# One chunk in place of two: sixteen tiles of attention and routing, then all 23 expert units in one tail

## The chip, the core and the metric

The kernel runs on one core of one Trainium2 chip. The metric is the device time of one execution in microseconds. The times below are of whole executions; the trace is of one profiled execution, and its span is somewhat shorter than that execution's own time. PE is TensorE, DVE is VectorE, ACT is ScalarE, POOL is GpSimd, SP is SyncE.

## What is computed

Two sublayers on `x` of 8 x 256 rows of 128 numbers. First cross-attention with 16 heads of 8 over 64 context rows of the same batch entry; each head keeps its 32 largest scores of 64 and takes the softmax over them. Then a mixture of eight experts, each row going to the one expert with the largest router probability. Both come in through a tanh gate.

```python
x = x + tanh(g_xattn[0]) * xattn(layernorm(x), ctx)      # top 32 of 64 keys per head
x = x + tanh(g_ffn[0]) * ffn(layernorm(x))

def ffn(x):                                              # eight experts, F = 512
    probs = softmax(x @ w_router)                        # (rows, 8)
    sel = argmax(probs); wgt = probs[sel]
    for e in range(8):
        h = relu(x @ w1[e] + b1[e])
        y = h @ w2[e] + b2[e]
        out = out + where(sel == e, wgt, 0)[:, None] * y
    return out
```

All biases are nonzero, and everything is in float32.

## The kernel before

The 2048 rows are sixteen tiles of 128 rows. The order of work on each engine is written out by hand in functions of the same name on each engine (`step`, `drain`), and semaphores tie them.

**The loop.** `step(k)` does three things at once: the search of tile k on DVE (the 16 largest of each half by `MAX8`, with POOL taking out the first eight), the attention of tile k - 1, and the router of tile k - 2. On PE a step holds `probabilities` (transposes of the scores with a mask of the dropped ones), `own_rows` and `logits` of the router, `scores` of tile k + 1, `values`, `rank` (the row's place among those of its expert: one small matmul for each tile of the chunk so far), `context_rows`, `output` and `count_dropped`. The count says whether exactly half of the scores were dropped; ACT squares its error (`count_squared`) and DVE reads it into a register and branches to a slow search (`drop_exactly`) if it is not zero (`check_ties`). `keep_warm(n, bank)` issues n matmuls of 512 columns whose result nobody reads; the numbers `IDLE_...` say how many stand where.

**Chunks and units.** The tiles are in two chunks, of ten and of six (`SIZES`). When a chunk's last tile is routed, `dispatch` works out on DVE how its rows fill blocks of 128 rows of one expert each. `scatter(k)` on POOL writes the normalised rows of tile k to their slots in a buffer in HBM, `xs`. A unit is one block with its expert's weights: a chunk of s tiles has s + 7 units, so there are 17 and 13, 30 in all. For a unit SP loads the block's rows (65 KB, `load_rows`) and the expert's weights (578 KB, `load_weights`, into a ring of nine slots); PE transposes the rows, makes the hidden layer in four matmuls (`unit_hidden`), ACT applies bias and ReLU, PE makes the product in four more (`unit_products`), ACT or DVE scales it by the row's share (`unit_out`), and POOL adds it to the output in HBM by an indirect DMA (`place`). Each matmul of float32 operands shows as two rows of the trace.

**Where units run.** The 17 units of chunk 0 run beside the steps 13, 14 and 15 and in the drain, as `BESIDE` says: three, three and two in the steps, nine in the drain. The drain finishes attention and router of the last two tiles. The 13 units of chunk 1 follow in a tail. Its first three row blocks are loaded from ACT's queue, the others by SP. `AHEAD` is how many units' weights SP issues ahead of the wait for the scatters.

**The PSUM banks that the change touches.** `ps_att` holds attention's values, context and output of a tile; `ps_rou` the router's transposed rows, logits, ranks and totals.

Of the kernel before, what the change touches and what calls it, by code (L numbers as in the profile page):

```python
# [38 lines left out]
SIZES = (10, 6)  # L39
# [11 lines left out]
AHEAD = (2, 2)  # L51
# [14 lines left out]
IDLE_STEP, IDLE_COUNTED = 7, 7  # L66
IDLE_LOAD = 10

BESIDE = {13: 3, 14: 3, 15: 2, 16: 4, 17: 4, 18: 1}
# [31 lines left out]
def build(nc, t):  # L101
    ctx = ExitStack()
    with ctx:
# [122 lines left out]
        ps_c, ps_o, ps_count = ps_att[:, 144:272], ps_att[:, 272:400], ps_att[0:1, 400:402]  # L226
# [78 lines left out]
        def _(sp):  # L305
# [50 lines left out]
            for k in range(STARTS[1]):  # L356
                store_own(k)
            first, last = [[Unit(n) for n in range(UNIT0[ch], UNIT0[ch + 1])] for ch in range(CHUNKS)]
            sp.wait_ge(blocks_ready, 1)
            for u in first[:AHEAD[0]]:  # L360
                load_weights(u)
            rows_landed(0)
            for u in first[:AHEAD[0]]:
                load_rows(u)
            for u in first[AHEAD[0]:RING]:
                load_rows(u)
                load_weights(u)
            for u in first[RING:]:
                load_rows(u)
            for u in first[RING - 1:]:  # L370
                if u.n >= RING:
                    load_weights(u)
                for k in OWN_AFTER.get(u.n, ()):
                    store_own(k)
            sp.wait_ge(blocks_ready, 2)
            for u in last[:AHEAD[1]]:
                load_weights(u)
            rows_landed(1)
            for u in last[AHEAD[1]:]:
# [8 lines left out]
        def _(pool):  # L388
# [102 lines left out]
            def drain():  # L491
                late = beside(TILES) + beside(TILES + 1) + beside(TILES + 2)
                for left in beside(TILES - 1)[1:]:
                    place(left)
                rsqrt_second(TILES - 1)
                scatter(TILES - 2)
                place(late[0])
                scatter(TILES - 1)
                for u in late[1:]:
                    place(u)  # L500
# [15 lines left out]
        def _(act):  # L516
# [142 lines left out]
            def step(k):  # L659
# [50 lines left out]
            def load_rows(u):  # L710
                left = Unit(u.n - ROWS)
                act.wait_ge(stored[left.turn], 16 * (left.turns + 1))
# [3 lines left out]
            def drain():  # L716
                a, r = TILES - 1, TILES - 2
                u, v, w = beside(TILES), beside(TILES + 1), beside(TILES + 2)
                exponentials(a)
                unit_hidden(u[0])  # L720
# [705 lines left out]
```

## Time and profile before

| | us |
|---|---|
| three executions | 298.68, 295.24, 292.69 |
| their median | 295.24 |
| the profiled execution's own time | 290.57 |
| its span | 288.6 |
| busy in the span: PE, DVE, ACT, POOL | 258.2, 224.9, 158.7, 152.8 |

The profiled execution is at the low end of the times. A sum made on its trace is compared with 290.57 and then carried to the median. The sixteen drop masks (`drop`, one a step) start from 23.7 to 221.6 and are used as marks of the steps.

### The profile page before, as it was taken

To read this page: it belongs to the slowest core of one execution; us is meant where nothing else is said; L and a number is where in the kernel's file an instruction comes from. 1 tells how busy PE (TensorE), PEld (TensorE's weight loads), DVE (VectorE), ACT (ScalarE), POOL (GpSimd) and SP (SyncE) were. 2 spreads that over 40 slices of the span, in tenths; PEclk is the share of its full clock that TensorE was granted. 3 is DMA by queue.
4 is the path that set the end of the run, shared out by engine and by line. 5 is a ranking of instruction groups with operands and counts; after the bars stand their busy time and mean duration, and the time that the engine had idled before them with its cause. 6 is when DMAs were issued, how large, how long until landed. Compare 5 with 4: busy or idle time off the path is not lost.

```text
span 288.6 us, 7251 instructions
## 1 busy us (share of the span) xinstructions
PE 258.2 (89%) x1948; PEld 189.6 (66%) x1970; DVE 224.9 (78%) x1452; ACT 158.7 (55%) x509; POOL 152.8 (53%) x140
## 2 busy tenths in 40 slices
PE   6575999899999999999999999999999799879980
PEld 3252756566574757566575747589978698869980
DVE  4898999989999999999989999989998026224430
ACT  2553459556545344665444343478783578447750
POOL 5755424534443534435443525347886604888883
PEclk9999999999999999999999989999997999999997
DMA  6899800000000000000000006787396521899920
GB/s 203 320 383 379 284 11 5 18 4 20 18 3 18 5 19 1 21 1 22 18 3 19 3 10 202 253 249 198 72 304 228 116 93 17 260 335 370 300 27 0
DMA packets 20063, 34.75 MB, mean 120 GB/s; under 512 B 4400, under 2 KB 13360, under 8 KB 20016
## 3 DMA queue, kind: packets, MB, share of 16 engines
q1 hardware_dynamic: 14320, 31.51, 32.8%
q0 software_dynamic: 4832, 2.13, 4.9%
q10 hardware_dynamic: 864, 0.59, 0.7%
q8 instruction: 16, 0.26, 0.4%
q14 instruction: 31, 0.25, 0.3%
HBM read 21.60 MB, written 13.53 MB: 122 GB/s over the span
## 4 chain that ended last, share of the span: by engine, by line
PE 55%; issue 15%; DVE 11%; ACT 7%; DMA 5%; POOL 3%; POOLq 1%; ACTq 1%; SPq 0%; DVEq 0%
PE ps_p L1072 22%; PE ps_att L1226 8%; DVE ranks L828 5%; PE ps_p L1196 5%; POOL out L453 3%; PE ps_h L1140 3%; PE ps_p L1197 2%; DMA x_all<-in_x 2%; PE ps_yx L1146 2%; PE ps_rou L1219 2%; DMA xs_ring<-xs 2%; PE ps_att L1237 2%; ACT h_t L563 1%; PE ps_h L1072 1%; ACT xn_t L606 1%
## 5 line engine op out<-in xcount | busy, mean ns | idle before, releaser
L1072 PE MATMUL ps_p<-warm_bf 128*128 128x512 bf16 x322 | 78.5, 384 | 1.3 <-issue 0.6
L472 POOL TENSOR_TENSOR rest<-pairs,top_mark 128x512 f32<-128x512 f32 x32 | 37.8, 1181 | 40.9 <-DVE top_mark L836 40.9
L828 DVE MAX8 ranks<-pairs 128x8 f32<-128x32 f32 x512 | 50.5, 174 | 5.1 <-issue 4.5
L453 POOL DMA_INDIRECT out<-y_sb,xs_ring x30 | 46.9, 1563 | 12.4 <-issue 10.1
L1072 PEld LDWEIGHTS ps_p<-warm_bf 128*128 128x128 bf16 x336 | 31.2, 99 | 31.6 <-issue 1.2
L828 DVE MAX8 ranks<-rest 128x8 f32<-128x32 f32 x512 | 50.5, 177 | 0.2 <-issue 0.2
L464 POOL TENSOR_TENSOR z_sb<-s_sb,row_max 128x1024 f32<-128x1024 f32 x16 | 30.4, 1901 | 17.8 <-DVE chosen L928 17.8
L444 POOL DMA_INDIRECT xs<-rows,slot_now x16 | 16.5, 1034 | 43.2 <-ACT rows L644 29.6
L602 ACT ACTIVATE p_t<-ps_p 128x1024 f32<-128x1024 f32 x16 | 16.4, 1024 | 35.0 <-PE ps_p L1197 35.0
L1226 PEld LDWEIGHTS ps_att<-vb,p_t 128*128 128x128 f32 x256 | 30.5, 192 | 1.7 <-ACT p_t L602 0.4
L1226 PE MATMUL ps_att<-vb,p_t 128*128 128x18 f32 x256 | 29.8, 259 | 0.2 <-ACT p_t L602 0.2
L563 ACT ACTIVATE h_t<-ps_h,w_ring 128x128 f32<-128x128 f32 x76 | 21.7, 369 | 11.6 <-PE ps_h L1140 9.6
L1196 PE MATMUL ps_p<-const,z_sb 128*128 128x128 f32 x128 | 23.7, 279 | 2.4 <-DVEq L860 1.9
L836 DVE SCALAR_TENSOR_TENSOR top_mark<-pairs,ranks 128x512 bf16<-128x512 f32 x32 | 22.1, 692 | 1.1
L1197 PE MATMUL ps_p<-drop_id,drop 128*128 128x128 bf16 x128 | 22.7, 219 | 0.0
L1196 PEld LDWEIGHTS ps_p<-const,z_sb 128*128 128x128 f32 x128 | 18.0, 141 | 6.0 <-DVEq L860 2.4
L621 ACT ACTIVATE c_t<-ps_att 128x128 f32<-128x128 f32 x16 | 4.4, 277 | 30.6 <-PE ps_att L1231 30.6
L1140 PE MATMUL ps_h<-xs_t,w_ring 128*128 128x128 f32 x152 | 20.4, 277 | 0.0
L1146 PE MATMUL ps_yx<-w_ring,h_t 128*128 128x128 f32 x128 | 18.6, 290 | 1.3 <-ACT h_t L563 0.8
L977 DVE SCALAR_TENSOR_TENSOR drop<-s_sb,limit 128x1024 bf16<-128x1024 f32 x16 | 19.5, 1220 | 0.0
L1140 PEld LDWEIGHTS ps_h<-xs_t,w_ring 128*128 128x128 f32 x152 | 18.6, 192 | 0.1
L1113 PE MATMUL ps_s<-kb,q_t 64*128 64x256 f32 x128 | 18.2, 402 | 0.3 <-ACT q_t L541 0.2
(159 smaller groups left out, 501.5 us busy)
## 6 DMA issues: line engine op xcount, KB each, us to landing
w_ring<-in_w SPq DMA_DIRECT2D x30, 578.0 KB, 5.4
xs<-blank SPq DMA_DIRECT2D x1, 5200.0 KB, 16.4
xs<-blank SPq DMA_DIRECT2D x1, 3120.0 KB, 25.4
xs_ring<-xs SPq DMA_DIRECT2D x27, 65.0 KB, 3.4
out<-x SPq DMA_DIRECT2D x16, 64.0 KB, 1.6
xs<-blank SPq DMA_DIRECT2D x2, 455.0 KB, 20.8
x_all<-in_x SPq DMA_DIRECT2D x1, 768.0 KB, 6.5
out<-y_sb,xs_ring POOLq DMA_INDIRECT x30, 5.6
```

What stands on the lines that cost most here:

```text
L453: nc.gpsimd.indirect_dma_start(t["out"], bass.IndirectOffsetOnAxis(xs_ring[:, u.row_slot, PLACE:PLACE + 1].bitcast(U32), 0), y_sb[:, u.tur ...
L464: nc.gpsimd.tensor_tensor(z_sb[:, par].rearrange("p j (h n) -> p (j h) n", h=2), s_sb[:, par], row_max[:, par].unsqueeze(2).to_broadcast([ ...
L472: nc.gpsimd.tensor_tensor(rest[:, rows, :], pairs[:, par, rows, :], top_mark[:, rows, :], ALU.subtract).then_inc(removed, 1)
L563: last = nc.scalar.activation(h_t[:, u.par, c, :], bank[:, c, :], ACT.Relu, bias=w_ring[:, u.slot, 2 * F + c:2 * F + c + 1])
L828: last = nc.vector.max(ranks[:, g, 8 * r:8 * r + 8], src[:, g, :])
L836: nc.vector.scalar_tensor_tensor(top_mark[:, rows, :], pairs[:, k % 2, rows, :], 0.0, ranks[:, rows, 7:8].to_broadcast([P, HEADS, HN]), AL ...
L1072: nc.tensor.matmul(bank, warm_bf[:, 0:P], warm_bf[:], start=True, stop=True)
L1140: last = nc.tensor.matmul(bank[:, c, :], w_ring[:, u.slot, c * P:c * P + P], rows_t, start=True, stop=True)
L1146: last = nc.tensor.matmul(y, h_t[:, u.par, c, :], w_ring[:, u.slot, F + c * D:F + c * D + D], start=(c == 0), stop=end and c == FC - 1)
L1196: nc.tensor.matmul(ps_p[:, j, :], z_sb[:, par, j, :], ident, start=True, stop=False, is_transpose=True)
L1197: last = nc.tensor.matmul(ps_p[:, j, :], drop[:, par, 2 * j:2 * j + 2, :].rearrange("p h n -> p (h n)"), drop_id[:], start=False, stop=True)
L1226: last = nc.tensor.matmul(ps_pv[:, j, :], p_t[:, j, :], vb[:, k // 2, j, :], start=True, stop=True)
```

## The change

The two chunks become one of sixteen tiles with 23 units. No unit stands beside a step or in the drain: all 23 run in the tail. SP stores the own part of all sixteen tiles first, then loads one unit's weights, waits for all scatters and loads the rest. The number of warm-up matmuls behind the count goes from 7 to 3 in each step; the drain gets warm-up matmuls where units stood. The count's result moves from `ps_att` to `ps_rou`, and its wait from the previous tile's `x1` to the rank of the tile before that. In the last step the logits come behind the place of a unit, which is empty now, and in the last two ACT squares the count ahead of its other work.

```diff
-SIZES = (10, 6)
+SIZES = (16,)
-AHEAD = (2, 2)
+AHEAD = (1,)
-IDLE_STEP, IDLE_COUNTED = 7, 7
+IDLE_STEP, IDLE_COUNTED = 7, 3
+IDLE_OWN, IDLE_ROUTE, IDLE_ROWS = 10, 3, 20
-BESIDE = {13: 3, 14: 3, 15: 2, 16: 4, 17: 4, 18: 1}
+BESIDE = {}
...
-        ps_c, ps_o, ps_count = ps_att[:, 144:272], ps_att[:, 272:400], ps_att[0:1, 400:402]
+        ps_c, ps_o = ps_att[:, 144:272], ps_att[:, 272:400]
+        ps_count = ps_rou[0:1, P + 3 * E_N:P + 3 * E_N + 2]
...
-            for k in range(STARTS[1]):
+            for k in range(TILES):
                 store_own(k)
...
-                if has(k, 1):
-                    own_values(k - 1)
                 if k == TILES - 1:
                     count_squared(k)
                 if has(k, 1):
+                    own_values(k - 1)
                     own_variance(k - 1)
...
             def count_dropped(k):
                 pe.wait_ge(drop_ready, k + 1)
-                if k >= 1:
-                    pe.wait_ge(x1_ready, k)
+                if k >= 2:
+                    pe.wait_ge(rank_read, k - 1)
...
-                if rou:
+                if rou and has(k, -1):
                     logits(r)
                 beside_hidden(k, 1)
+                if rou and not has(k, -1):
+                    logits(r)
```

The drain of PE is now this; those of ACT, DVE and POOL are the old ones without their units, but that ACT normalises the last tile but one ahead of the exponentials:

```diff
+                probabilities(a, IDLE_DROP[0])
+                own_rows(r)
+                logits(r)
+                keep_warm(IDLE_EXP, ps_h1[:])
                 values(a)
+                rank(r)
+                keep_warm(IDLE_CN, first_p)
                 context_rows(a)
+                keep_warm(IDLE_CT, first_p)
                 output(a)
+                keep_warm(IDLE_OWN, first_p)
                 own_rows(a)
+                keep_warm(IDLE_EXP, ps_h1[:])
                 logits(a)
+                keep_warm(IDLE_ROUTE, ps_h1[:])
                 rank(a)
+                keep_warm(IDLE_ROWS, ps_h1[:])
```

PE at the end of a plain step, from the output of tile k - 1 to the transposes of the next step. Before:

```order
L1239 MATMUL ps_att<-x_all,const 128x128
L1072 MATMUL ps_p<-warm_bf 128x512 x7
L1205 MATMUL ps_att<-ones_col,count 1x1
L1206 MATMUL ps_att<-removed_weight,count 1x1
L1207 MATMUL ps_att<-removed_weight,count 1x1
L1072 MATMUL ps_p<-warm_bf 128x512 x15
L1196 MATMUL ps_p<-const,z_sb 128x128
```

The same place now:

```order
L1185 MATMUL ps_att<-x_all,const 128x128
L1014 MATMUL ps_p<-warm_bf 128x512 x7
L1151 MATMUL ps_rou<-ones_col,count 1x1
L1152 MATMUL ps_rou<-removed_weight,count 1x1
L1153 MATMUL ps_rou<-removed_weight,count 1x1
L1014 MATMUL ps_p<-warm_bf 128x512 x11
L1138 MATMUL ps_p<-const,z_sb 128x128
```

Between the count and the transposes stand 11 warm-up matmuls in place of 15, and the count writes another bank.

PE in the drain, from the logits of the last tile to the first rows of a unit of the tail (L1127 and L1069 transpose a unit's rows; `ps_h` and `ps_s` take hidden layers, `ps_yx` and `ps_s` products). Before:

```order
L1219 MATMUL ps_rou<-wr,xn_t 128x8
L1140 MATMUL ps_s<-xs_t,w_ring 128x128 x4
L1177 MATMUL ps_rou<-chosen,ones_bf 128x8 x6
L1178 MATMUL ps_rou<-base,first_row_bf 128x8
L1180 MATMUL ps_rou<-chosen,ones_bf 128x8 x5
L1181 MATMUL ps_rou<-chosen,before 128x8
L1146 MATMUL ps_yx<-w_ring,h_t 128x128 x4
L1140 MATMUL ps_h<-xs_t,w_ring 128x128 x4
...
L1146 MATMUL ps_s<-w_ring,h_t 128x128 x4
L1072 MATMUL ps_att<-warm_bf 128x512 x4
L1127 MATMUL ps_p<-const,xs_ring 128x128 x2
```

The same place now:

```order
L1165 MATMUL ps_rou<-wr,xn_t 128x8
L1014 MATMUL ps_h<-warm_bf 128x512 x3
L1119 MATMUL ps_rou<-chosen,ones_bf 128x8 x16
L1120 MATMUL ps_rou<-base,first_row_bf 128x8
L1122 MATMUL ps_rou<-chosen,ones_bf 128x8 x15
L1123 MATMUL ps_rou<-chosen,before 128x8
L1014 MATMUL ps_h<-warm_bf 128x512 x20
L1069 MATMUL ps_p<-const,xs_ring 128x128 x2
```

The units between the last router work and the tail are gone, with 20 warm-up matmuls in their place, and the last rank and total are 33 small matmuls in place of 13. At the drain's start, the 7 and 3 of the last step and the 8 of `probabilities` now stand in one row of 18.

POOL at the end of the program (`rstd` is the power for the layernorm, `xs` a scatter, `out` a placement). Before:

```order
L432 TENSOR_TENSOR rstd<-var_eps,half_neg 128x1
L453 DMA out<-y_sb,xs_ring 2048x128
L432 TENSOR_TENSOR rstd<-var_eps,half_neg 128x1
L444 DMA xs<-rows,slot_now 7040x130
L453 DMA out<-y_sb,xs_ring 2048x128
L444 DMA xs<-rows,slot_now 7040x130
L453 DMA out<-y_sb,xs_ring 2048x128 x21
```

Now:

```order
L430 DMA xs<-rows,slot_now 17280x130
L418 TENSOR_TENSOR rstd<-var_eps,half_neg 128x1
L458 TENSOR_TENSOR rest<-pairs,top_mark 128x512 x2
L450 TENSOR_TENSOR z_sb<-s_sb,row_max 128x1024
L430 DMA xs<-rows,slot_now 17280x130
L418 TENSOR_TENSOR rstd<-var_eps,half_neg 128x1 x2
L430 DMA xs<-rows,slot_now 17280x130 x2
L439 DMA out<-y_sb,xs_ring 2048x128 x23
```

The placement that stood between the last two scatters is gone, and all placements follow the last scatter.

## Rows read from the trace of the kernel before

**Rows 1.** The page's first line.

```profile
span 288.6 us, 7251 instructions
```

**Rows 2.** Fifteen stretches, drop to drop: length, DVE busy, granted clock, DMA share, GB/s.

```profile
102.10:115.20 13.10, 12.35 (x86) 1.00 0.04 11
...
167.50:182.70 15.20, 14.35 (x95) 0.96 0.45 140
...
sum 197.90, DVE 185.31; mean DVE 12.35
```

**Rows 3.** Who waited for whom: us in total, times, longest.

```profile
DVE rden L932 <- PE ps_att L1226: 5.5, 4, 4.5
DVE ranks L828 <- issue: 4.8, 10, 1.4
...
DVE top L924 <- PE ps_rou L1219: 3.3, 8, 1.0
```

**Rows 4.** Timeline of PE in a plain step: start, us, work.

```profile
103.98 3.41 PE L1072 MATMUL ps_p<-warm_bf 128*128 128x512 bf16 x15
107.23 0.27 PE L1196 MATMUL ps_p<-const,z_sb 128*128 128x128 f32 x1
...
108.60 0.28 PE L1215 MATMUL ps_rou<-const,rows 128*128 128x128 f32 x1
...
110.72 1.85 PE L1226 MATMUL ps_att<-vb,p_t 128*128 128x18 f32 x16
```

**Rows 5.** Timelines of DVE, ACT and POOL behind the loop; last line: chain of waits.

```profile
222.78 0.08 DVE L977 DVE_READ_ACCUMULATOR drop<-s_sb,limit 128x1 f32 x1
...
229.49 1.02 ACT L602 ACTIVATE p_t<-ps_p 128x1024 f32<-128x1024 f32 x1 [1.70 <-PE ps_p L1197]
...
235.85 0.29 ACT L626 ACTIVATE x<-ps_att 128x128 f32<-128x128 f32 x1
...
237.50 0.57 POOL L432 TENSOR_TENSOR rstd<-var_eps,half_neg 128x1 f32<-128x1 f32 x1 [7.27 <-ACT var_eps L637]
...
242.13 0.17 DVE L866 SCALAR_TENSOR_TENSOR slot_terms<-ps_rou,chosen 128x8 f32<-128x8 f32 x1 [0.58 <-PE ps_rou L1181]
...
244.55 3.06 DMA xs<-rows,slot_now
```

**Rows 6.** Timelines of PE, DVE and POOL in the tail.

```profile
258.70 1.06 PE L1140 MATMUL ps_h<-xs_t,w_ring 128*128 128x128 f32 x8
258.80 0.35 DVE L915 SCALAR_TENSOR_TENSOR y_sb<-ps_yx,xs_ring,biased 128x128 f32<-128x128 f32 x1 [3.73 <-PE ps_yx L1146]
...
277.55 1.06 PE L1140 MATMUL ps_h<-xs_t,w_ring 128*128 128x128 f32 x8
...
281.10 0.35 DVE L915 SCALAR_TENSOR_TENSOR y_sb<-ps_yx,xs_ring,biased 128x128 f32<-128x128 f32 x1 [1.21 <-PE ps_yx L1146]
...
283.02 1.55 POOL L453 DMA_INDIRECT out<-y_sb,xs_ring  x1 [0.30 <-issue]
```

**Rows 7.** SP's timeline in the tail; DMA issues: count, KB each, us to landing.

```profile
250.77 0.33 SPq L335 DMA_DIRECT2D w_ring<-in_w  x1
...
269.32 0.33 SPq L335 DMA_DIRECT2D w_ring<-in_w  x1
...
w_ring<-in_w SPq DMA_DIRECT2D x30, 578.0 KB, 5.4
```

**Rows 8.** Stretches (length; PE, PEld, DVE, ACT, POOL; clock, DMA, GB/s); GB/s by slice; timeline.

```profile
253.00:274.00 21.00, 19.42 (x169) 18.65 (x169) 7.45 (x20) 13.26 (x51) 17.37 (x12) 1.00 1.07 339
...
165.40:168.80 3.40, 3.40 (x9) 1.31 (x8) 3.40 (x11) 0.67 (x2) 0.26 (x1) 0.50 0.03 7
...
284.80:288.60 3.80, 0.00 (x0) 0.00 (x0) 0.00 (x0) 0.00 (x0) 0.00 (x0) 0.51 0.02 0
...
GB/s 203 320 383 379 284 11 5 18 4 20 18 3 18 5 19 1 21 1 22 18 3 19 3 10 202 253 249 198 72 304 228 116 93 17 260 335 370 300 27 0
...
165.25 2.62 PE L1072 MATMUL ps_p<-warm_bf 128*128 128x512 bf16 x6
```

More of the change, by code:

```diff
@@ L354, in store_own @@
                 sp.dma_start(t["out"][k * P:k * P + P, :], x1[:, k, :]).then_inc(own_out[ch], 16)
-            for k in range(STARTS[1]):
+            for k in range(TILES):
                 store_own(k)
-            first, last = [[Unit(n) for n in range(UNIT0[ch], UNIT0[ch + 1])] for ch in range(CHUNKS)]
+            last = [Unit(n) for n in range(UNIT0[-1])]
             sp.wait_ge(blocks_ready, 1)
-            for u in first[:AHEAD[0]]:
+            for u in last[:AHEAD[0]]:
                 load_weights(u)
             rows_landed(0)
[L363 to L379, printed above, removed]
+            for u in last[AHEAD[0]:]:
                 blk = block_of(sp, u)
@@ L717, in drain @@
                 a, r = TILES - 1, TILES - 2
-                u, v, w = beside(TILES), beside(TILES + 1), beside(TILES + 2)
+                normalise_own(r)
                 exponentials(a)
-                unit_hidden(u[0])
-                normalise_own(r)
                 router_rows(r)
+                router_exponentials(r)
                 context(a)
-                router_exponentials(r)
-                unit_hidden(u[1])
+                slot_and_share(r)
                 own_values(a)
                 own_variance(a)
-                unit_hidden(u[2])
                 normalise_own(a)
                 router_rows(a)
-                group_rows(TILES + 1)
-                slot_and_share(r)
-                unit_hidden(u[3])
                 router_exponentials(a)
                 slot_and_share(a)
-                unit_hidden(v[0])
-                unit_hidden(v[1])
-                unit_hidden(v[2])
-                group_rows(TILES + 2)
-                act.wait_ge(blocks_ready, 2)
-                for par in range(2):
-                    act.wait_ge(scattered[1][par], 16 * sum(k % 2 == par for k in range(STARTS[1], TILES)))
-                first = units_after()[:FIRST_ROWS]
-                load_rows(first[0])
-                unit_hidden(v[3])
-                load_rows(first[1])
-                unit_hidden(w[0])
-                load_rows(first[2])
+                act.wait_ge(blocks_ready, 1)
+                for par in range(2):
+                    act.wait_ge(scattered[0][par], 16 * (TILES // 2))
+                for unit in units_after()[:FIRST_ROWS]:
+                    load_rows(unit)
             act.wait_ge(consts_in, 16)
@@ L1134, in unit_hidden @@
                     pe.wait_ge(s_ready, TILES)
[L1135 to L1136 removed]
+                elif u.n >= 2:
                     pe.wait_ge(h_ready, u.n - 1 if u.late >= 1 else u.n)
```

68 lines of the change are left out of this document (7 added, 61 removed).

## The prediction

> **What bounds the kernel now.** I read the page's first part, then the DVE's busy time per step of the attention loop, then who waits for whom, then the timelines of one plain step, of the end of the loop and of the tail. The span is 288.6 us [rows 1]. It has three stretches. The loop of sixteen steps runs to 222.85, the end of the last drop mask [rows 5]. A middle stretch runs from there to 247.6, when the last scatter has landed. The tail is the rest, 41.0 us.
>
> In the loop, fifteen drop-to-drop intervals take 197.9 us and hold 185.3 us of DVE work [rows 2]. A plain interval is 13.1 us for 12.35 of work. The reader should see where the missing time stands: 3.3 us, in 8 places, the DVE waits for the router logits, which are a PE result; 4.8 us, in 10 places, it waits for nothing that the profile names, ahead of the search [rows 3]. (The row of `rden` has 5.5 us, of which 4.5 is one wait behind the loop, so 1.0 is in it.) PE in turn is nearly unbroken in such a step because it is filled: after the count it runs 15 warm-up matmuls in 3.25 us (103.98 to 107.23), ahead of them 7 more [rows 4]. So a plain step is bound by PE by a few tenths, at a period of 13.1, and by DVE just below.
>
> In the middle, one long dependent chain runs over all engines, with units between its links. In the tail, PE is packed: hidden layers start at 258.70 and ten units later at 277.55, 1.885 us a unit [rows 6]. POOL ends it one place late: the last `y_sb` starts at 281.10 and its placement only at 283.02.
>
> **The change, part by part.**
>
> *Steps.* Four warm-up matmuls fewer per step at 0.217 us (3.25 / 15) give PE 0.87 us a step. The count no longer waits for `x1`. DVE's order in the steps is otherwise the same. All PE waits of DVE in the loop are shorter than 0.87 but one of 1.0, and in that step the count also waited for `x1`; so I let them all go: 3.3 + 1.0 = 4.3. Next late is DVE itself. The plan of the first chunk leaves the loop: its interval has 14.35 of DVE work against 12.35, so 2.0 and a gap of 0.2 [rows 2, 3]. Small gaps below the page's threshold give 0.2. Sum: -6.7. The seventeen units' hidden layers and products on PE and their outputs and row copies on ACT leave the loop too, but they lay beside DVE's work, and what DVE waited for them is in the 3.3 and 1.0. Bounds: nothing but the plan goes (-2.0), and all of DVE's idle time goes (-14.6, second rival). The new waits of the count (for `rank_read`, two tiles back) are for DVE work that stands ahead of the drop in the same step, so PE and what is queued behind it pay nothing.
>
> The 4.8 us are not PE's. They fall ahead of the search that follows the test for ties, which reads a register and branches over some hundred instructions. If they were a late count, the shorter PE would return them; the row puts them to no one [rows 3], so I keep them. The Trainium skill, "Runtime: NRT & Kernel Launch", Instruction fetch mechanics, says that a taken branch to a target outside the fetched window stalls for a DMA fetch. By it the gaps stay and the sum stands; by a late count it would be 4.8 us lower.
>
> *From the last drop to the last scatter, 24.8 us before.* Without units the chain is: count 0.3; 18 warm-ups in a row (7 + 3 + 8), 3.9; transposes with the mask 1.4 (107.23 until the next work at 108.60); exponentials 1.02 [rows 5]; router rows and logits and two warm-ups, 1.1; values 1.7 (the row's 1.85 with its tail) [rows 4]; rank, then six warm-ups, 1.7; context rows to the end of the output, 1.4; own values to the request of `rstd`, 1.65 (235.85 to 237.50); power and normalising, 1.5; transpose, copy, logits, 1.2; route 0.7; rank of the last tile, 33 small matmuls, 1.05; slots until POOL can issue 0.8; scatter 3.06 [rows 5]. Together 22.5: -2.3. What goes is POOL, which was busy with placements when the last slot was there (242.13) and issued the scatter at 244.55 [rows 5]. What takes its place is the warm-ups, 18, 6 and 10 in a row, which are on the path. Bounds: -5 (if PE's fillers are hidden by ACT and DVE) and +3 (each filler at half clock, below).
>
> *Tail.* 23 units in place of 13, so ten more hidden/product pairs: 10 x 1.885 = +18.9. The start is the same: three row loads from ACT's queue, one after the other, and the first result 11.2 us after the scatter (258.80 less 247.6) [rows 5, 6]. There are no leftover placements, so POOL, at 1.55 of work each, keeps up: the last follows its result by 0.65 and not by 1.9, -1.3. From the last placement to the end stays 5.6. Sum +17.6. The seven units saved (30 to 23) all came out of the time beside steps, where they cost little; the ten added are on PE's path.
>
> *What the tail asks of SP and the DMA.* SP issues rows and weights for one unit each 2.06 us (250.77 to 269.32, nine units) [rows 7], slower than PE's 1.885. With 13 units the lead was enough: the last weights were issued at 269.32, some 6 us later landed, and were used at 277.55. With 23 the last weights are issued 4.25 + 19 x 2.06 = 43.4 after the scatter and land at about 49; PE wants them at 11.2 + 22 x 1.885 - 3.9 = 48.8. A tie, cost 0 to 1.
>
> *Clock.* PE has nothing from the end of its 20 last warm-ups (about 23 after the last drop) until the first rows land at about 28. The trace has one such pause: PE stopped at 281.1, and from 284.8 the granted clock is the lower level, 1.2 GHz; at the lower level six warm-ups took 2.6 us, where six at 0.217 are 1.3 [rows 4, 8]. So I expect the tail's first units at the lower clock, at twice 0.9 for each half unit: two to four halves, 1.8 to 3.4 us; one part of it hides the SP tie. I take +1.7 for both together; bounds 0 and +4.
>
> **Sum.** -6.7 - 2.3 + 17.6 + 1.7 = +10.3: a span of 298.9 and, with the 1.97 us around it, 300.9 for the profiled execution's kind. That execution (290.57) is 4.67 below the median 295.24; I put the difference to the median: **305.5 us**. A measurement of this kernel can tell about 2% from no change.
>
> **Rivals.** *DVE alone bounds the steps.* If the unnamed gaps came from a late count, all DVE idle time in the loop goes: 185.3 - 2.0 = 183.3 for the intervals, -14.6 in place of -6.7. It decides from the point where PE reaches the count before DVE ends the drop. For it: PE is ahead by then. Against it: the row names no releaser, where late logits are named [rows 3]. The total is then +2.4, 297.6: not slower. If the middle also gave its -5, 295. Faster than 289.3 needs 5 us more, for which I find no row.
>
> *The DMA bounds the tail.* The DMA share was 1.07 at 339 GB/s in the tail before [rows 8]. The new tail moves 23 x 658 KB and 1.05 MB of output, 16.2 MB: at 339 GB/s 47.8 us, so the last weights land at about 50, 1.2 late, inside my 1.7. If the outputs, now 89 real rows a placement in place of 68, cost in proportion, 2.2 us a unit, the last weights land at 52.5: +3.7 in place of 1.7, 307.5 us. Against it: landing times of weights stay at 5.4 [rows 7]. The trace has slices of 383 and 379 GB/s [rows 8]. The Trainium skill, "DMA: Bandwidth & Descriptors", Where 436 GB/s comes from, puts the limit from HBM at about 358 GB/s a core; by it the stream takes 45.2 us, and this rival would not happen. The slices lie above its figure, so I give the rival little.
>
> *The clock falls elsewhere.* In the loop it fell at 165.4, behind values and a run of 8-column matmuls [rows 8]; the ranks are longer now (up to 14 before the drain, 33 at its end), and four fillers are gone. Each fall in the loop costs about 1.2 us once the slack of 0.5 is used, and in the middle up to 2 with 18 fillers. Four of them: +5, 310 us.
>
> *The count does not do what it should.* If the count in its new bank were spoiled, each tile would take the slow branch, 64 searches and 64 replacements at 0.1 us or more: over 190 us on top.
>
> **How the numbers follow.** Forecast 0.56; DVE alone 0.17 for a time within 2% and 0.03 for faster; DMA 0.13; clock 0.10; count 0.01. Slower by over 2% (above 301.1): 0.80, within: 0.17, faster: 0.03. The range goes from 299.5, half way into the first rival, to 311, the clock case and one more.
>
> **What would show it.** Right: drop masks 12.6 us apart, or 12.95 with a gap ahead of the search; no DVE wait for logits; the last drop ends near 216; last scatter landed 22.5 later; 1.89 us a unit; the first result 12 to 13 us after the scatter, at the lower clock. Wrong: intervals near 13.1 or near 12.35; units at 2.1 or above with PE waiting for `w_ring`; the drain above 25 us.

## The result, and the profile after

| | before | after |
|---|---|---|
| median of four executions each, same chip | 296.41 | 304.14 |
| lowest to highest | 292.69 to 298.68 | 301.90 to 305.00 |
| profiled execution, own time | 290.57 | 303.36 |
| its span | 288.6 | 301.5 |

The ratio is 1.0335, 95% interval 1.0205 to 1.0464: the changed kernel is slower. The ratios leave out executions that took over 1.5% more than the fastest of the same kernel: of before 298.68 and 297.58, which is why 1.0335 is more than the 1.026 of the two medians. Forecast were 305.5 us, and a span of 298.9. The span grew by 12.9 us where the sum had 10.3; the medians differ by 7.7. Both differences are taken up in the section on the prediction.

First the page of the changed kernel, its first line, the granted clock and the transfer rate of the 40 slices; they answer to [rows 1] and to the GB/s row of [rows 8].

```profile
span 301.5 us, 7056 instructions
...
PEclk9999999999999999799999999999788777999998
...
GB/s 223 329 288 386 226 4 10 11 21 1 20 18 2 21 1 21 18 3 19 1 21 10 12 18 3 19 11 12 19 2 18 47 316 336 328 351 347 347 99 0
```

The transfers of the units, two blocks in the row of before, are one block at the end, and the granted clock is lower in front of it and in its first slices.

**The loop.** The stretches from drop to drop, columns as in [rows 2] with the other engines between (length, then busy time of PE, PEld, DVE, ACT and POOL, clock, DMA share, GB/s): two plain steps, the step where the plan of the first chunk stood before, and the sum of the fifteen.

```profile
99.42:111.95 12.53, 12.28 (x91) 7.76 (x90) 12.27 (x88) 6.38 (x20) 5.83 (x5) 1.00 0.05 13
...
150.11:162.95 12.84, 12.32 (x96) 7.83 (x95) 12.26 (x86) 6.38 (x20) 5.83 (x5) 1.00 0.04 12
162.95:175.48 12.53, 12.28 (x97) 7.87 (x96) 12.27 (x88) 6.38 (x20) 5.82 (x5) 1.00 0.04 13
...
sum 189.14, PE 179.39 PEld 114.14 DVE 182.14 ACT 101.33 POOL 86.33; mean PE 11.96 PEld 7.61 DVE 12.14 ACT 6.76 POOL 5.76
```

189.14 in place of 197.90: -8.8. A plain step takes 12.53 or, with a gap ahead of the search, some 0.3 more. Who waited for whom on DVE, as in [rows 3]:

```profile
DVE top L885 <- PE ps_rou L1165: 16.7, 2, 8.7
...
DVE ranks L791 <- issue: 3.9, 9, 0.7
DVE rden L893 <- PE ps_att L1172: 1.3, 1, 1.3
```

The wait for logits now has two instances, both behind the loop, where 16.7 us is nothing but DVE with nothing else to do. In the loop there is none. The gaps that the profile names to no one are still there: 3.9 us in 9 places. One stretch at the lower clock (a fall, for short) lies in the loop ahead of its last step, 3.41 us from 122.07 on. It crosses from one step into the next, and the second of these is 12.78 long where the same step is 12.52 in run 7, without a fall there: 0.25 us.

**The middle.** PE from the last rank of the loop to the first rows of the tail, with the slots on DVE, the last scatter on POOL and the row loads on ACT's queue; these answer to [rows 4] and [rows 5].

```profile
210.81 2.72 PE L1014 MATMUL ps_p<-warm_bf 128*128 128x512 bf16 x6
...
215.01 0.19 PE L1151 MATMUL ps_rou<-ones_col,count 128*1 128x1 f32 x2
...
224.74 2.72 PE L1014 MATMUL ps_p<-warm_bf 128*128 128x512 bf16 x6
...
234.96 6.02 PE L1014 MATMUL ps_h<-warm_bf 128*128 128x512 bf16 x20
244.30 0.33 PE L1069 MATMUL ps_p<-const,xs_ring 128*128 128x128 f32 x1 [3.32 <-DMA xs_ring<-xs]
...
246.38 1.91 PE L1081 MATMUL ps_s<-xs_t,w_ring 128*128 128x128 f32 x8
...
235.13 0.17 DVE L829 SCALAR_TENSOR_TENSOR slot_terms<-ps_rou,chosen 128x8 f32<-128x8 f32 x1 [1.09 <-PE ps_rou L1123]
...
236.50 1.12 POOL L430 DMA_INDIRECT xs<-rows,slot_now  x1 [3.99 <-ACT rows L624]
...
239.93 2.53 ACTq L690 DMA_DIRECT2D xs_ring<-xs  x3
```

The last drop ends at 213.81 (222.86 in [rows 5]). ACT issues its first row load 1.06 us after the last scatter has landed (before: 244.55 + 3.06 = 247.61, and the load at 248.67), so the landing is at 238.87 here, and I read it so in every kernel below. From drop to landing that is 25.06 us, where it was 24.75 and I forecast 22.5. Two runs of six warm-ups take 2.72 us here. Six take 1.46 in the same place at the higher clock (in the ninth run below): the clock was granted at its lower level, 1.2 GHz, in both. The first delays the count, the second the context rows.

**The tail.** First and last results on DVE, last two placements on POOL; then three stretches as in [rows 8]; then SP's issues with the rows that one of them brings, and the page's rows on issues. They answer to [rows 6] and [rows 7].

```profile
252.35 0.35 DVE L876 SCALAR_TENSOR_TENSOR y_sb<-ps_s,xs_ring,biased 128x128 f32<-128x128 f32 x1 [5.98 <-PE ps_s L1087]
...
294.89 0.35 DVE L876 SCALAR_TENSOR_TENSOR y_sb<-ps_s,xs_ring,biased 128x128 f32<-128x128 f32 x1 [1.21 <-PE ps_s L1087]
...
294.58 1.55 POOL L439 DMA_INDIRECT out<-y_sb,xs_ring  x1 [0.30 <-issue]
296.43 1.55 POOL L439 DMA_INDIRECT out<-y_sb,xs_ring  x1 [0.30 <-issue]
```

```profile
210.90:214.30 3.40, 3.40 (x12) 1.17 (x9) 2.85 (x13) 0.52 (x3) 0.90 (x1) 0.51 0.00 0
245.00:251.80 6.80, 5.17 (x23) 4.88 (x24) 0.29 (x1) 2.36 (x9) 0.00 (x0) 0.50 0.99 357
253.00:274.00 21.00, 21.00 (x190) 21.00 (x190) 7.71 (x23) 14.42 (x55) 17.09 (x11) 1.00 1.08 337
275.00:295.00 20.00, 19.23 (x161) 18.22 (x160) 6.30 (x20) 12.51 (x46) 15.28 (x11) 1.00 0.83 236
```

```profile
266.01 0.33 SPq L345 DMA_DIRECT2D xs_ring<-xs  x1
...
268.01 0.33 SPq L345 DMA_DIRECT2D xs_ring<-xs  x1
...
275.22 0.33 PE L1069 MATMUL ps_p<-const,xs_ring 128*128 128x128 f32 x1 [0.16 <-DMA xs_ring<-xs]
```

```profile
w_ring<-in_w SPq DMA_DIRECT2D x23, 578.0 KB, 6.0
xs_ring<-xs SPq DMA_DIRECT2D x20, 65.0 KB, 5.8
```

The first result comes 13.5 us after the landing (11.2 before), after a pause of PE and then units at the lower clock: eight rows of a hidden layer in 1.91 where 1.06 is usual. From there thirteen results stand 1.895 apart. The last ten steps are 2.28, 2.17, 1.97, 1.97, 2.13, 1.95, 2.02, 1.96, 1.78 and 1.56. SP issues rows 2.00 us apart, and the rows of 268.01 are transposed at 275.22, 7.2 us later: there PE has caught up with its rows. Two things used up its lead. SP's 2.00 is more than PE's 1.895, and the loads take longer: a row block that SP issues between 246 and 264 lands 4.3 to 5.3 us later (median 4.5), one issued from 266 on 6.7 to 7.3 (median 7.0). The weights' loads go from a median of 5.6 to 7.7 in the same two stretches; the 6.0 of the page is the median of all 23. What makes them slower there no run shows.

### The profile page after: what moved, and what is told of

Same layout as the page of the kernel before. It is cut to its first block and busy times, and to the rows that moved or that the text cites. A ratio compares the mean times of both kernels' runs of the same rounds, so it can differ in the third digit from the quotient of the medians.

```text
span 301.5 us, 7056 instructions
## 1 busy us (share of the span) xinstructions
PE 269.8 (90%) x1963; PEld 182.8 (61%) x1963; DVE 222.7 (74%) x1445; ACT 151.5 (50%) x477; POOL 141.3 (47%) x133
## 5 line engine op out<-in xcount | busy, mean ns | idle before, releaser
L1014 PE MATMUL ps_p<-warm_bf 128*128 128x512 bf16 x379 | 95.1, 391 | 0.0
L458 POOL TENSOR_TENSOR rest<-pairs,top_mark 128x512 f32<-128x512 f32 x32 | 37.1, 1159 | 43.9 <-DVE top_mark L799 43.9
L1014 PEld LDWEIGHTS ps_p<-warm_bf 128*128 128x128 bf16 x379 | 35.4, 100 | 35.8 <-issue 3.3
L439 POOL DMA_INDIRECT out<-y_sb,xs_ring x23 | 35.7, 1552 | 24.7 <-issue 24.7
L1138 PE MATMUL ps_p<-const,z_sb 128*128 128x128 f32 x128 | 24.4, 285 | 2.8 <-DVEq L823 2.8
L876 DVE SCALAR_TENSOR_TENSOR y_sb<-ps_s,xs_ring,biased 128x128 f32<-128x128 f32 x12 | 4.2, 351 | 18.6 <-PE ps_s L1087 18.6
L418 POOL TENSOR_TENSOR rstd<-var_eps,half_neg 128x1 f32<-128x1 f32 x16 | 9.2, 573 | 18.6 <-ACT var_eps L617 18.3
L543 ACT ACTIVATE h_t<-ps_s,w_ring 128x128 f32<-128x128 f32 x48 | 13.7, 369 | 8.1 <-PE ps_s L1081 8.1
L564 ACT ACTIVATE s_sb<-ps_s 128x1024 f32<-128x1024 f32 x16 | 16.4, 1024 | 2.7 <-PE ps_s L1055 2.6
```

Source lines behind the costliest of these rows:

```text
L439: nc.gpsimd.indirect_dma_start(t["out"], bass.IndirectOffsetOnAxis(xs_ring[:, u.row_slot, PLACE:PLACE + 1].bitcast(U32), 0), y_sb[:, u.tur ...
L458: nc.gpsimd.tensor_tensor(rest[:, rows, :], pairs[:, par, rows, :], top_mark[:, rows, :], ALU.subtract).then_inc(removed, 1)
L1014: nc.tensor.matmul(bank, warm_bf[:, 0:P], warm_bf[:], start=True, stop=True)
L1138: nc.tensor.matmul(ps_p[:, j, :], z_sb[:, par, j, :], ident, start=True, stop=False, is_transpose=True)
```

## The experiments

Theory: the loop's gain is fewer warm-ups on a PE that bound the step; the loss is ten more units on PE's path; and the two places that went worse than forecast, middle and start of the tail, are the clock's. The runs bear out the first two, and the other two only in part. I call D the end of the last drop, L the landing of the last scatter. All ratios are to the kernel before on the same chip; all loops are measured from the first to the last drop.

| run | median us | ratio, interval | loop | D to L | L to first result | L to last result | span |
|---|---|---|---|---|---|---|---|
| before | | | 197.9 | 24.8 | 11.2 | (13 units) 33.5 | 288.6 |
| changed | 304.14 | 1.0335 [1.0205, 1.0464] | 189.1 | 25.1 | 13.5 | 56.0 | 301.5 |
| 1: seven warm-ups | 312.43 | 1.0484 [1.0406, 1.0563] | 198.5 | 27.8 | 13.5 | 55.3 | 312.6 |
| 2: none in the drain | 304.24 | 1.0151 [1.0053, 1.0250] | 192.3 | 24.9 | 13.0 | 54.7 | 303.7 |
| 3: warm until rows | 304.62 | 1.0281 [1.0186, 1.0376] | 189.9 | 25.5 | 12.8 | 54.9 | 301.1 |
| 4: seven rows by ACT | 303.53 | 1.0212 [1.0126, 1.0298] | 189.8 | 24.9 | 13.4 | 55.4 | 302.2 |
| 5: two chunks, new steps | 285.37 | 0.9641 [0.9536, 0.9746] | 192.8 | 24.2 | | 33.6 | 282.9 |
| 6: count as before | 305.65 | 1.0306 [1.0211, 1.0400] | 192.3 | 27.3 | 13.4 | 55.5 | 306.4 |
| 7: gaps filled in the drain | 303.65 | 1.0295 [1.0195, 1.0395] | 190.0 | 22.5 | 12.0 | 55.4 | 300.4 |
| 8: first rows by SP | 303.67 | | 189.8 | 25.2 | 10.1 | 54.1 | 301.4 |
| 9: 4 and 7 together | 303.12 | 1.0303 [1.0220, 1.0386] | 190.9 | 24.1 | 12.0 | 54.0 | 300.8 |

The traces of runs 2 and 6 are of executions of 305.46 and 308.18 us that their ratios leave out. The ratio of run 2 rests on the two executions of 300.67 and 303.01, with spans of 298.6 and 301.2. Run 8 has no ratio on record. The rows of runs 1 to 4 come from one chip, those of 5 to 8 from a second and run 9 from a third, so their medians are not compared with each other across these groups.

**1. Seven warm-ups again behind the count.**

```diff
-IDLE_STEP, IDLE_COUNTED = 7, 3
+IDLE_STEP, IDLE_COUNTED = 7, 7
```

> The one-chunk kernel with 7 warm-up matmuls behind the count again, in place of 3; all else as changed. Theory (the loop's gain came mostly from PE being 0.87 us shorter a step): PE is again the later engine in most plain steps, the wait of DVE for the router logits comes back with 0.2 to 0.5 us in some ten steps, and the fifteen drop-to-drop intervals take 192 to 193.5 us in place of 189.1, span near 305. Rival (the gain came from the count's freed wait, from the plan and from the units that left the steps): the intervals stay within 0.5 of 189.1, no wait for logits, span 301 to 302.

The loop took 198.5: the direction was right, the size more than twice too small. A step beside a fall of the clock, and the sum, in that kernel:

```profile
140.40:155.00 14.60, 14.11 (x102) 9.28 (x103) 12.37 (x88) 7.05 (x22) 6.33 (x5) 0.96 0.04 11
...
sum 198.50, PE 189.03 PEld 122.00 DVE 183.36 ACT 100.14 POOL 87.75; mean PE 12.60 PEld 8.13 DVE 12.22 ACT 6.68 POOL 5.85
```

The wait for logits is back, in eleven steps of the loop. Twelve steps away from a fall are together 4.3 us longer than in the changed kernel, from nothing to 0.7 each; that is the part I had counted. Three steps beside a stretch at the lower clock (126.43, 140.40 and 181.46) take 13.97, 14.60 and 14.68, 0.8 to 1.5 over the 13.2 of their neighbours, and make up the other 5.1. So between these two executions the loop differs by 9.4 us, but some 3.7 of that are three falls of the clock, where the changed kernel's trace has one in these steps, for 0.25.

It would be tempting to say that the slack of 0.87 us a step makes a fall free, since the one in the changed kernel cost 0.25. The other one-chunk kernels, with the same three warm-ups, show otherwise. The steps behind a fall in runs 3 and 7, and the step of the changed kernel that answers to both:

```profile
174.99:188.37 13.38, 13.06 (x101) 8.60 (x102) 12.37 (x88) 7.06 (x22) 5.82 (x5) 0.98 0.04 12
...
176.69:190.08 13.39, 13.07 (x101) 8.60 (x102) 12.36 (x85) 7.06 (x22) 5.82 (x5) 0.98 0.04 12
...
175.48:188.01 12.53, 12.28 (x98) 7.90 (x97) 12.27 (x88) 6.38 (x20) 5.82 (x5) 1.00 0.04 13
```

That is 0.85 us for a fall, and runs 4 and 8 have it too (13.38 for 12.53). In run 9 three falls cost about 0.5, 0.9 and 0.6. With three warm-ups a fall thus cost 0.2 to 0.9 in these traces, with seven 0.8 to 1.5; that the slack makes it cheaper is likely, that it makes it free is wrong. The loops of runs 3, 4, 7, 8 and 9 take 189.8 to 190.9, so the changed kernel's 189.1 is the shortest of six.

**6. The count in its old bank, behind `x1`, with three warm-ups.**

```diff
-        ps_c, ps_o = ps_att[:, 144:272], ps_att[:, 272:400]
-        ps_count = ps_rou[0:1, P + 3 * E_N:P + 3 * E_N + 2]
+        ps_c, ps_o, ps_count = ps_att[:, 144:272], ps_att[:, 272:400], ps_att[0:1, 400:402]
...
-                if k >= 2:
-                    pe.wait_ge(rank_read, k - 1)
...
+                if k >= 1:
+                    pe.wait_ge(x1_ready, k)
```

> The one-chunk kernel with the count in attention's bank and its old wait for the own values again, 3 warm-ups behind it as changed. Theory (the fillers gave the loop's gain, the count's bank gave next to none): one step, that in which ACT spreads the keys (49 to 62 us), gets back up to 0.7; the fifteen intervals take 189 to 190.5 and the span is 301 to 303. Rival (the count's wait was on the path of each step): DVE waits ahead of the search after the test for ties, intervals 191.5 or more.

The edit also puts ACT's work on the last tile but one ahead of the last count's square again. The steps up to the eleventh are those of the changed kernel (12.54 there at 48.67):

```profile
48.94:61.49 12.55, 11.46 (x84) 7.60 (x85) 12.28 (x86) 7.33 (x23) 6.01 (x5) 1.00 0.04 12
```

So neither the bank nor the wait bought time: in a step without a fall they cost nothing. The step that ACT spreads the keys in, 12.55, got nothing back. The sum, 192.3, lies where the rival had it, but for another reason: of the 3.2 us more, 2.9 stand in the last three steps, beside four stretches at the lower clock (from 173.45 on). Run 2, which has the new bank and the new wait, fell into the same four, and its steps are as long. The middle one of the three in run 6, and the same in run 2:

```profile
189.16:202.99 13.83, 13.60 (x96) 8.76 (x97) 12.37 (x86) 6.26 (x20) 6.23 (x5) 0.87 0.03 10
...
189.63:203.49 13.86, 13.46 (x96) 8.48 (x97) 12.38 (x88) 6.26 (x20) 6.21 (x5) 0.87 0.03 10
```

Both loops take 192.3, so the old wait made the falls no dearer either.

**5. Two chunks as before, with only the new steps: count in the new bank, three warm-ups.**

```diff
 (the kernel before)
-IDLE_STEP, IDLE_COUNTED = 7, 7
+IDLE_STEP, IDLE_COUNTED = 7, 3
...
+        ps_count = ps_rou[0:1, P + 3 * E_N:P + 3 * E_N + 2]
...
-                if k >= 1:
-                    pe.wait_ge(x1_ready, k)
+                if k >= 2:
+                    pe.wait_ge(rank_read, k - 1)
```

> The kernel before with only the step's part of the change: 3 warm-up matmuls behind the count in steps without units (7 before), and the count in the router's bank with the new wait. Two chunks, units beside the steps, the old drain and tail stay. Theory (the loop's gain is the fillers' and does not need one chunk): in steps 1 to 12 the waits for logits go, 3 to 3.5 us less up to step 12, nothing in the steps with units; the rest of the program is the old one, so the span is 284.5 to 286 and the ratio to before 0.98 to 0.99. Rival (the gain needs the units and the plan out of the loop): span 287.5 to 289, ratio 0.995 to 1.0.

285.37 us, ratio 0.9641 [0.9536, 0.9746]: faster than both kernels, and by more than expected. All four executions (284.46 to 289.38) are below all seven of the kernel before on that chip (293.93 and up). The step with the plan, a step with units in it, and the sum:

```profile
163.81:178.69 14.88, 12.67 (x87) 7.77 (x87) 14.20 (x97) 6.48 (x20) 5.83 (x5) 1.00 0.45 143
...
191.22:204.48 13.26, 13.21 (x122) 12.02 (x122) 12.41 (x88) 10.60 (x38) 11.24 (x9) 1.00 0.53 138
...
sum 192.79, PE 180.27 PEld 124.12 DVE 184.30 ACT 112.70 POOL 95.72; mean PE 12.02 PEld 8.27 DVE 12.29 ACT 7.51 POOL 6.38
```

This splits the change in two, in the spans of the traces. (The span is 5.7 us below that of before, the times some 10: the traced execution of before is at the low end of its times. What the other executions of before lose, no trace shows.) The new steps take 5.1 us off the loop of the kernel before (197.9 to 192.8). One chunk takes another 3.7 off: the plan, 14.88 to 12.53, the steps with units in them, 13.26 and 11.99 to 12.83 and 11.75, and 0.6 in the first step, 12.98 to 12.37. Against that it puts L to last result from 33.6 to 56.0. From this kernel to the changed one the span grows from 282.9 to 301.5, 18.6 us. The units beside the steps had cost 0.7 us in the loop. In the middle, D to L is 24.2 with nine units in it and 25.1 without any, but the 25.1 has two falls of the clock on its path; against the 22.5 of run 7, which has none, the nine units cost up to 1.7.

**2. No warm-ups between the last drop and the output.**

```diff
-                elif not m and k not in FRONT_STEP:
+                elif not m and k not in FRONT_STEP and k < TILES - 1:
                     keep_warm(IDLE_STEP, first_p)
...
-                if att and not m:
+                if att and not m and k < TILES - 1:
                     keep_warm(IDLE_COUNTED, first_p)
...
-                probabilities(a, IDLE_DROP[0])
+                probabilities(a, 0)
...
-                keep_warm(IDLE_CN, first_p)
```

> The one-chunk kernel without the 18 warm-up matmuls ahead of the last transposes (10 in the last step, 8 in the drain) and without the six behind the rank of tile 14. Theory (they are on the path of the middle stretch): the transposes start 1.2 us behind the count and not 4.1, context rows 1.3 to 2.7 earlier; from the last drop to the last scatter landed 25.1 becomes 20 to 21, span near 297. Rival (the idle PE is put to the lower clock and the chain slows by as much, or ACT's work on tile 14 becomes the later one): the stretch shortens by less than 2 us, span 299.5 to 301.5.

In the traced execution the stretch stayed at 24.9, as the rival had it. The granted clock behind the drop, and the values, which took 1.85 us in [rows 4]:

```profile
221.50:235.20 13.70, 12.13 (x62) 8.66 (x62) 1.34 (x9) 5.19 (x18) 1.37 (x3) 0.51 0.02 6
```

```profile
225.60 3.44 PE L1172 MATMUL ps_att<-vb,p_t 128*128 128x18 f32 x16
```

24 warm-ups went, and the chain behind the count ran at 1.2 GHz for 13.7 us, with each PE link longer. But this execution was one of the long ones, and it lost time to four falls in the loop too. The two that the ratio counts, 300.67 and 303.01, average 301.8, where the counted ones of runs 3 and 4 on the same chip average 304.0 and 303.8. So a gain of some 2 us is possible, the intervals of the ratios overlap, and whether the shorter executions keep the clock there stays open.

**7. More warm-ups in the drain, in its gaps.**

```diff
-IDLE_OWN, IDLE_ROUTE, IDLE_ROWS = 10, 3, 20
+IDLE_OWN, IDLE_ROUTE, IDLE_ROWS = 14, 4, 20
...
                 own_rows(r)
+                keep_warm(5, ps_h1[:])
                 logits(r)
```

> The one-chunk kernel with warm-up matmuls where PE stood idle in the drain: five more between the rows and the logits of tile 14, four more ahead of the rows of tile 15, one more ahead of the last rank. They fit into waits of 1.2, 1.0 and 0.3 us. Theory (gaps of PE in the drain bring the lower clock): no fall between 213 and 238, from the last drop to the last scatter landed 22.3 to 23.3 us in place of 25.1. Rival (the falls follow the values and ranks, whatever fills the gaps): the falls stay, 25 to 26 us.

PE from the count on, the same two places as above:

```profile
215.98 0.19 PE L1151 MATMUL ps_rou<-ones_col,count 128*1 128x1 f32 x2 [0.20 <-DVE drop L938]
...
225.90 1.24 PE L1014 MATMUL ps_p<-warm_bf 128*128 128x512 bf16 x5
```

```profile
239.49 2.52 ACTq L690 DMA_DIRECT2D xs_ring<-xs  x3
```

No stretch at the lower clock lies between 214 and 238, the count starts 0.05 us after the drop's end, and D to L is 22.5, the sum of the forecast. With ten more warm-ups the same chain is 2.6 us shorter. One trace can't say that they kept the clock, but run 9 has the same ones, and in neither does a fall begin between D and L; in each of the seven other one-chunk traces at least one does, and D to L is 24.9 to 27.8 there. Yet the time is 303.65: L to last result is 55.4, since from the ninth result on PE waits for rows (steps of 2.65, 2.09, 2.02, 2.19, 2.27).

**3. Warm-ups until the first rows land.**

```diff
-IDLE_OWN, IDLE_ROUTE, IDLE_ROWS = 10, 3, 20
+IDLE_OWN, IDLE_ROUTE, IDLE_ROWS = 10, 3, 36
```

> The one-chunk kernel with 36 warm-up matmuls in place of 20 ahead of the tail, so that PE is busy until the first rows land. Theory (clock and late loads hide each other): the first unit's result comes 11.2 to 11.8 us behind the last scatter in place of 13.45, but from about unit 11 on PE waits for row loads that SP issues 2.0 us apart and that take 7 us, so the last result stays within 0.5 us of 56.0 behind the scatter, and the span within 0.6 of 301.5. Rival (the clock is the whole cost): the last result comes 2 us earlier, span near 299.5.

The first rows on PE:

```profile
244.94 0.33 PE L1069 MATMUL ps_p<-const,xs_ring 128*128 128x128 f32 x1 [1.78 <-DMA xs_ring<-xs]
```

The 36 did not reach to the rows: PE still stood idle for 1.78 us ahead of the first block, and for 0.39 and 1.63 ahead of the next two. The first result came 0.7 us sooner after L, not the 1.7 to 2.3 expected, and the clock fell nevertheless, from 247.14 for 6.8 us, while the row loads came one at a time. So the run doesn't price the fall. No unit waited for rows late in the tail: all steps but the first (2.70) and the last two are 1.895, and the last result is at L + 54.9, between the theory (56.0) and the rival (54.0). The rows that SP issued from 266 on landed after 5.8 to 6.3 us here, where the changed kernel's took 6.7 to 7.3.

**4. Seven row blocks from ACT's queue in place of three.**

```diff
-FIRST_ROWS = 3
+FIRST_ROWS = 7
...
             unit_rows(units[0])
+            load_rows(units[4])
             unit_rows(units[1])
+            load_rows(units[5])
             unit_hidden(units[0])
+            load_rows(units[6])
```

> The one-chunk kernel with seven row blocks loaded from ACT's queue in place of three (four ahead of the tail, three between its first instructions), so that SP is about 4 us earlier with all later units. Theory A (SP's issue sets the time at which late rows land): PE no longer waits for rows in the second half of the tail, pace 1.895 us a unit throughout, last result 1.0 to 1.2 us earlier, span near 300.4. Theory B (the DMA engines are full): loads issued earlier take longer, the 7 us of landing grow to 9 or more, PE waits as before, span 301 to 302.

The steps of 2.0 to 2.3 at the end are gone; late in the tail DVE waits for each product by 1.04 and no more:

```profile
290.39 0.35 DVE L879 SCALAR_TENSOR_TENSOR y_sb<-ps_yx,xs_ring,biased 128x128 f32<-128x128 f32 x1 [1.04 <-PE ps_yx L1090]
292.29 0.35 DVE L879 SCALAR_TENSOR_TENSOR y_sb<-ps_s,xs_ring,biased 128x128 f32<-128x128 f32 x1 [1.04 <-PE ps_s L1090]
```

SP's row loads landed after 5.7 to 6.8 us, not the 9 of theory B, and the same bytes moved, with slices of up to 395 GB/s. So the late steps of the changed kernel were rows that came too late by SP's pace and by the longer landing together, and issuing them earlier covers both; the DMA's rate is not what bounds the tail. The second step was 2.67, at the lower clock, so from L to the last result it is 0.6 us better, 55.4 and not the 54.8 to 55.0 expected, which a median can't show.

**8. As 4, but the first block of rows from SP, the next from ACT.**

```diff
             rows_landed(0)
+            load_rows(last[0])
...
-                for unit in units_after()[:4]:
+                for unit in units_after()[1:4]:
```

> The one-chunk kernel as in the run with rows from ACT's queue, but with the first block's rows issued by SP and the next three by ACT, so that three blocks come off two queues. Theory (the start of the tail is paced by the three row loads that ACT issues 1.27 us apart): the first unit's result comes 12.0 to 12.4 us behind the last scatter in place of 13.4, and since late rows have 4 us of lead there, the last result comes as much earlier: span near 301 where the profile of that run had 302.2. Rival (the start is set by the lower clock): first result still 13 or more behind.

The first result came at L + 10.1, 3.4 us earlier than in the changed kernel and earlier than expected, with the first two row loads on two queues: the first three blocks are transposed at 4.3, 4.5 and 6.5 us after L, where the changed kernel has 5.4, 7.2 and 9.9. The clock fell here for 3.4 us (from 246.33) and not for 6.8, so part of the 3.4 may be the clock's. But a PE that starts 3.4 sooner meets the rows of SP sooner: from the eighth result on most steps are 1.93 to 2.08 a unit, about the pace at which SP issues:

```profile
267.07 0.33 PE L1073 MATMUL ps_p<-const,xs_ring 128*128 128x128 f32 x1
...
269.09 0.33 PE L1073 MATMUL ps_p<-const,xs_ring 128*128 128x128 f32 x1
```

The last result is at L + 54.1: 1.9 of the 3.4 arrived, and against run 4, on which the edit stands, 1.3 of 3.3 where all of it was expected.

**9. Runs 4 and 7 together.**

```diff
-FIRST_ROWS = 3
+FIRST_ROWS = 7
...
-IDLE_OWN, IDLE_ROUTE, IDLE_ROWS = 10, 3, 20
+IDLE_OWN, IDLE_ROUTE, IDLE_ROWS = 14, 4, 20
...
                 own_rows(r)
+                keep_warm(5, ps_h1[:])
                 logits(r)
```

> The changed kernel with both of two edits that moved the end little each alone: more warm-ups in the drain (five ahead of the logits, 14 in place of 10, 4 in place of 3) and seven row blocks loaded from ACT's queue. Theory A (each early gain was eaten by the rows that SP issues 2.0 us apart): the stretch from the last drop's end to the landing of the last scatter stays at 22.5 us, the first result comes 12 to 13.4 after it, every unit follows at 1.895 with no wait for rows, and the last result starts 53.5 to 55.0 after the landing, where the two kernels apart had 55.4 each; the span is 298.5 to 300. Rival B (the weights' stream, 23 times 578 KB, sets the end whatever the rows do): the last result still starts 55.4 or more after the landing, with PE's waits at w_ring in place of xs_ring, and the span is 300.4 or more.

All steps are 1.895 but the third, 2.70, and the last two, which are shorter in every kernel; the last result is at L + 54.0: theory A in the tail. The middle missed the 22.5 expected: D to L is 24.1. PE ahead of and behind the count, where run 7 shows a count at 215.98:

```profile
214.78 1.49 PE L1017 MATMUL ps_p<-warm_bf 128*128 128x512 bf16 x3
...
217.71 0.19 PE L1154 MATMUL ps_rou<-ones_col,count 128*1 128x1 f32 x2
...
227.42 1.46 PE L1017 MATMUL ps_p<-warm_bf 128*128 128x512 bf16 x6
```

Three warm-ups took 1.49, one fall of the clock at the end of the last step, and the count started 1.6 after the drop (216.11). From count to landing it is 22.5 (217.71 to 240.20), as in run 7 (215.98 to 238.43). So the drain's chain itself is settled at 22.5, and what varies is a fall in front of or inside it. The span, 300.8, lies just above the 298.5 to 300 expected, by that 1.6. It is in the range of rival B, but the last result at 54.0 and the waits, which are for rows and not for weights, are not.

## Why the prediction was right, and where not

**The bound of the loop: right.** With 0.87 us a step less on PE every wait for logits in the loop went [rows 3]. The forecast was -6.7, the loop gave -8.8. The size was off by two parts. DVE's work fell by 3.2 us (185.31 to 182.14), of which 2.1 is the plan and 2.0 was forecast; the rest is 0.08 a step, 12.35 to 12.27, and it goes mostly with the wait for logits: in run 1 the steps with such a wait hold 12.36 to 12.39, and the one at 74.34 without it 12.28. DVE's idle time fell by 5.6 (12.6 to 7.0), 0.9 more than the sum had, and 0.9 is what the unnamed gaps lost (4.8 to 3.9). The -8.8 is also a lucky trace: the same loop takes 189.8 to 190.9 in runs 3, 4, 7, 8 and 9, which makes -7.0 to -8.1. The falls of the clock, 0.2 to 0.9 us each in this loop, are what differs. The sum had no term for them; the rival on the clock had them at 1.2 each.

**The unnamed gaps: kept, right.** They stand ahead of the search as before, most of them 0.41 or 0.09 us and in the same steps, though PE has 0.87 us a step less to do. So the rival in which DVE alone bounds the steps failed: 7.0 us of idle time are left. By the Trainium skill, "Runtime: NRT & Kernel Launch", Instruction fetch mechanics, a taken branch whose target lies outside the fetched window waits for a fetch; the trace agrees in that the gaps follow the branch of the test for ties and not PE. No run here took the branch out, so the cause is not shown.

**The middle: the step that failed.** I forecast 22.5 with every filler at the higher clock, and kept the half clock as a bound of +3. It took 25.1. Two falls hit two runs of fillers on the path: the count 1.2 us late (215.01 for 213.81), and six warm-ups at 2.72 for 1.46, 1.3 us. Together 2.5 of the 2.6. Run 7 without a fall gives the forecast's number, and run 9 with one just ahead gives 24.1. Whether taking the fillers away would get round it run 2 leaves open. In this place the rival on the clock was right, though not its four falls in the loop; runs 2 and 6 show that four can come (192.3 us).

**Ten more units on PE's path: right.** Last result less first: 22.3 with 13 units, 42.5 with 23, +20.2, of which 18.95 is 10 x 1.895 and 1.3 is waits for rows. I had put SP's tie down as 0 to 1, for the weights; it was the rows, and run 4 removes it. POOL lags less: the last placement starts 1.54 after its result starts, 1.92 before, -0.4 where I had -1.3. Placements start 1.85 apart at the end (294.58, 296.43) and the last two results 1.56, so POOL falls behind once more in the last unit, which I had left out.

**The start of the tail:** 13.5 for 11.2, +2.3, a little over the 12 to 13 forecast. It is at the lower clock as forecast. How much of it the clock costs is not shown, since it fell there in every one-chunk kernel, in run 3 too. Some of it is the row loads one behind the other on ACT's queue: run 8 takes the first from SP's and starts at 10.1.

**The DMA rival: not the bound, but nearer than the page's medians say.** It was to be ruled out by landing times of 5.4 us that stay. They did not stay: the weights' median of 6.0 hides 5.6 in the first half of the tail and 7.7 in the second. The last weights were issued 44.4 us after the landing of the scatter (43.4 forecast) and landed at 52.0 (49 forecast, 52.5 in the rival). The time came out at that rival's size for another reason, though: PE waited for rows and not for weights. In runs 4 and 9, with the same bytes, the late weights took 7.0 to 7.9 us as well, and no unit late in the tail waits.

**The sum.** By parts of the span: loop and its start -9.05, middle +0.3, L to last result +22.5, POOL -0.4, end -0.5 (5.1 for 5.6): +12.9 of span, within rounding. Forecast: +10.3. The middle was put 2.6 too low and the tail 2.3 too low (start and rows +3.6 where I had +1.7 for both, POOL's gain 0.9 less, the end 0.5 better), the loop 2.3 too high, so the last two cancel. The median came out near all the same, because of a second error of the other sign. I added 4.67 us, the distance of the profiled execution of before to its median; the profiled execution of the changed kernel lies 0.8 below its own. 2.6 too little and 3.9 too much leave 1.4. The agreement of 305.5 with 304.14 is thus in good part luck, and the measured ratio, 1.0335, is smaller than that of the spans, 1.045.

## What to carry to other kernels

Work that stands beside another engine's bound costs little there and its full price in a tail: seven units fewer in all came out of time that cost at most a few us (0.7 in the loop, up to 1.7 in the middle), and ten more were put where each is 1.9 us. Split such a change before taking it whole: the steps alone are 3.6% faster than before, the one chunk gives back about 18 us. Where two engines are within a few tenths of each other in a step, look for work of the later one that can go, here four warm-ups. Do not put a difference between two traces down to the edit before counting the falls of the clock in each. And count a late gain only after looking who is next, here the rows, which SP issues 2.0 us apart and which land later as the tail goes on.

## What was not expected of the hardware

- Fewer warm-ups didn't shorten the chain that they stood in, in the one trace of it: the granted clock was 0.51 for 13.7 us behind the last drop, and the values took 3.44 us in place of 1.85 (run 2, in an execution that was long altogether). With ten more, no fall began inside the chain in either of two traces, and it took 22.5 us from the count to the landing in both (runs 7 and 9).
- In the loop a fall of the clock of 3.4 us cost 0.2 to 0.9 us with three warm-ups behind the count (changed kernel, runs 3, 4, 7, 8 and 9) and 0.8 to 1.5 with seven (run 1).
- The clock fell at the start of the tail in the changed kernel and in run 3 alike (6.8 us, from 244.95 and 247.14), with the 20 warm-ups and with 36, of which the last ended 1.78 us ahead of the rows.
- A load takes longer late in the tail, though the bytes per unit stay the same: rows of 65 KB 7.0 us where they had taken 4.5, weights of 578 KB 7.7 where they had taken 5.6 (changed kernel). The rate reached 395 GB/s in a slice (run 4), all transfers of the core together. The Trainium skill, "DMA: Bandwidth & Descriptors", Where 436 GB/s comes from, puts the limit from HBM at about 358 GB/s a core; the measured slice is above it, and the slice decides.
